# Cross-attention with routed experts: the weighing of the values issued behind the projections of each round

**Trace summary.** How to read it: one execution, slowest core, us unless ns; L and a number is a source line. 1 busy time by engine, 2 the same in 40 slices (tenths; PEclk the granted TensorE clock), 3 DMA queues, 4 the chain that set the end, 5 groups by cost and what they waited for, 6 DMA issues and landing times.

```text
span 502.5 us, 7077 instructions
## 1 busy us (share of the span) xinstructions
PE 464.5 (92%) x2540; PEld 289.3 (58%) x2540; DVE 415.4 (83%) x678; ACT 232.7 (46%) x320; POOL 150.2 (30%) x174
## 2 busy tenths in 40 slices
PE   0277989999999999999999999999999799999997
PEld 0267545555555555555555555556555366988875
DVE  5998989889879897989889798989879725678876
ACT  1556535556464645645474554655464321612000
POOL 4758950514223240523323250423223100000000
PEclk9878799999999999999999999999999999999999
DMA  8804032404422431433233233413222730000011
GB/s 197 254 21 43 1 33 73 43 24 41 106 42 23 105 33 32 43 95 51 24 73 56 42 33 96 42 32 40 38 43 22 196 98 22 23 0 1 2 42 42
DMA packets 36274, 28.00 MB, mean 56 GB/s; under 512 B 16745, under 2 KB 30065, under 8 KB 36241
## 3 DMA queue, kind: packets, MB, share of 16 engines
q0 software_dynamic: 6320, 8.53, 16.5%
q1 hardware_dynamic: 29920, 19.03, 12.9%
HBM read 17.98 MB, written 1.11 MB: 38 GB/s over the span
## 4 chain that ended last, share of the span: by engine, by line
PE 81%; DVE 10%; DMA 4%; issue 2%; ACT 1%; POOL 0%; SPq 0%; ACTq 0%; DVEq 0%
PE psum L982 21%; PE psum L969 18%; PE psum L953 9%; PE psum L930 9%; PE psum L1109 9%; PE psum L913 4%; PE psum L1018 3%; PE psum L991 3%; PE psum L1025 2%; DVE probs L587 2%; DVE bn L577 1%; DMA attn_T<-in_ctx_dram 1%; DVE probs L683 1%; DVE psum_acc L691 1%; DMA wo_sb<-in_L_xattn_Wo_dram 1%
## 5 line engine op out<-in xcount | busy, mean ns | idle before, releaser
L349 POOL DMA_DIRECT2D k_rot<-k_sin x128 | 113.8, 1387 | 228.8 <-DVE k_rot L652 228.8
L466 ACT ACTIVATE probs<-psum 128x1024 f32<-128x1024 f32 x128 | 128.0, 1030 | 26.1 <-PE psum L969 26.1
L982 PE MATMUL psum<-probs,v_sb 128*64 128x512 f32 x512 | 124.4, 606 | 0.4 <-issue 0.4
L683 DVE TENSOR_SCALAR probs<-probs 128x1024 f32<-128x1024 f32 x128 | 89.4, 705 | 39.8 <-ACT probs L466 39.0
L691 DVE TENSOR_TENSOR psum_acc<-psum_acc,probs 128x1024 f32<-128x1024 f32 x96 | 118.1, 1230 | 3.3
L982 PEld LDWEIGHTS psum<-probs,v_sb 128*64 128x64 f32 x512 | 31.1, 136 | 60.6 <-issue 57.9
L969 PE MATMUL psum<-q_hi,k_hi 64*128 64x512 f32 x256 | 58.1, 451 | 3.0 <-ACT probs L466 3.0
L969 PE MATMUL psum<-q_lo,k_hi 64*128 64x512 f32 x256 | 51.4, 398 | 0.0
L969 PE MATMUL psum<-q_hi,k_lo 64*128 64x512 f32 x256 | 51.1, 396 | 0.0
L447 ACT CAST k_hi<-k_rot 128x512 fp32r<-128x512 f32 x32 | 19.8, 620 | 44.6 <-DMA k_rot<-k_sin 44.6
L953 PE MATMUL psum<-wv_h,ctxT_h 128*128 128x256 f32 x128 | 40.0, 312 | 0.0
(11 more groups left out here) (139 smaller groups left out, 737.8 us busy)
## 6 DMA issues: line engine op xcount, KB each, us to landing
k_rot<-k_sin POOLq DMA_DIRECT2D x128, 64.0 KB, 3.1
rden_b<-rden_scratch SPq DMA_DIRECT2D x32, 128.0 KB, 2.8
attn_T<-in_ctx_dram SPq DMA_DIRECT2D x4, 512.0 KB, 7.1
wqk_raw<-in_L_xattn_Wq_dram SPq DMA_DIRECT2D x8, 256.0 KB, 3.2
wqk_raw<-in_L_xattn_Wkv_dram SPq DMA_DIRECT2D x8, 256.0 KB, 3.6
wv_raw<-in_L_xattn_Wkv_dram SPq DMA_DIRECT2D x8, 256.0 KB, 3.7
W_nat<-in_L_ffn_W_dram SPq DMA_DIRECT2D x1, 2048.0 KB, 11.3
x_sb<-in_x_dram SPq DMA_DIRECT2D x2, 512.0 KB, 5.0
```

Source lines behind the costliest of these rows:

```text
L349: pool.dma_start(k_rot[to, half, :], k_sin[of, half, :], accum_op=ALU.add).then_inc(k_swapped[half], 16)
L466: nc.scalar.activation(probs[:, c % P_SLOTS, :, :], scores[c % 2], ACT.Exp, scale=SCALE).then_inc(exp_done, 1)
L683: nc.vector.tensor_scalar(chunk(c), chunk(c), E_MIN, E_MAX, ALU.max, ALU.min).then_inc(clipped, 1)
L982: last = nc.tensor.matmul(o_ps[head_rows(h), :], v_sb[:, u // 2 % 2, j, at + h * DHEAD:at + (h + 1) * DHEAD], probs[:, c % P_SLOTS, h, :], ...
```

**Old kernel.**

| what | value |
|---|---|
| median of three runs | 504.5 us (503.78 to 506.24) |
| the profiled execution's own time, and its span | 504.5 us, 502.5 us |
| TensorE matmul busy | 464.5 us (92%) |
| VectorE busy | 415.4 us (83%) |
| ScalarE busy | 232.7 us (46%) |
| GpSimd busy | 150.2 us (30%) |

**Reference program.**

```python
# x: (2, 512, 256), ctx: (2, 1024, 256), HEADS 16, DHEAD 64, 8 experts
lat = layer_norm(_layernorm(x)); ctx = layer_norm(ctx_1024)
q = lat @ Wq; k, v = split(ctx @ Wkv)          # each (2, heads, tokens, 64)
k = apply_rope(k, cos, sin)
attn = softmax(clip(q @ k.T * DHEAD ** -0.5, -11, 11))
x = x + (attn @ v) @ Wo + bo
xt = _layernorm(x)
probs = softmax(xt @ wg); idx = argmax(probs)   # one expert for each token,
mask = one_hot(idx) * (place in expert < C)     # C = 1024 / 8 tokens at most
x = x + gate * (xt @ W[idx] + b[idx])
```

**Patch.** In TensorE's program, in every round of the attention loop, the two calls of `weigh_values` and the call of `sum_probs` (round 0 alone) move from ahead of the projection to behind it. In the last unit they so move behind `wo_whole`. No other engine's program changes, and no wait is added or taken away.

```diff
                     if c + 2 < ST * UNITS:
                         score(c + 2)
                         score(c + 3)
-                    weigh_values(c)
-                    weigh_values(c + 1)
-                    if jj == 0 and u > 0:
-                        sum_probs(u - 1)
                     if w < UNITS:
                         if jj == 0:
                             project_k(w, 0)
@@ -1072,6 +1068,10 @@
                         wo_whole(jj)
                     if jj >= 2 and group < GROUPS:
                         project_v(group, 2 * (u % 2) + jj - 2)
+                    weigh_values(c)
+                    weigh_values(c + 1)
+                    if jj == 0 and u > 0:
+                        sum_probs(u - 1)
             sum_probs(LAST)
```

**Outcome.** The edit cost 0.9% of the run time.

The kernel after takes 509.85 us (median of five runs, 508.77 to 510.24) against 504.5 us: ratio 1.009, 95% interval 1.0069 to 1.011. It is slower. Ratios in this text are taken over all runs of a comparison and differ a little from the quotient of the two medians (1.0106 here): fifteen runs of the kernel after are on record, 507.69 to 510.86 us, with a median of 509.25 us. The median of the five lies 0.05 us above the upper end of the range that was given, that of the fifteen inside it. By the ratio the change cost about 4.5 us. The profiled executions took 504.5 us before and 510.5 us after, with spans of 502.5 and 508.5 us; the trace after is thus of one of the slower runs.

What follows compares the result with a forecast made beforehand. TensorE, busy throughout the attention loop, was taken to set the time. The loop counted as neutral, and 504.5 us plus 2.8 us of work displaced in the last unit gave 507.3 us, range 504.6 to 509.8 us.

Steps and rivals of the forecast that it cites:

- The loop was forecast neutral: Attention loop: TensorE, busy 300.00 of 300.00 us from 90 to 390 us, loses no work, so the pace stays.
- the case for a faster kernel (501.3 us): Attention loop: two new hand-overs on TensorE each round come 0.1 us per round cheaper over 60 rounds; chance of faster 0.08.
- That no new wait would appear in the loop: Attention loop: projections come one weighing (1.94 us) earlier, yet no new wait appears.
- The tightest demand: Attention loop: K's second projection, needing rotated terms ready at 380.43 us, would start near 381.94 us, leaving about 1.5 us slack.
- That the load would be issued at the same point: Last unit: wo_sb's load, issued at 394.63 us and taking 5.65 us, is held by sync queue and VectorE order, both unmoved.
- The cost of the idle, 2.8 us: Last unit: weighing and sum (2.79 us) move behind the output projection; TensorE idles about 394.0 to 400.3 us, later work moves 2.8 us.
- The clock: Last unit: a longer idle could stretch the output projection's first call beyond 5.16 us (the next took 3.72); no size given.
- The load's time: Last unit: the load of wo_sb was taken to last 5.65 us.
- That the tail would give little back: Tail: only 1.05 us of TensorE idle there, so earlier statistics of the first half can return little.

**Why the prediction was right in its main mechanism and too small in its size.**

The main cause: in the last unit the output projection stands where the other units have a projection, and its first call waits for a weight, wo_sb, whose load is issued late. Before, TensorE filled 2.79 us of that wait with the weighing and the sum of the probabilities; after, it waits idle and does them afterwards. With that one round alone in the new order the kernel took 508.1 us, 1.0087 times the kernel before, where the whole change made 1.009 (509.85 against 504.5 us). With the old order in that round alone it took 506.68 us, 1.0026 times. With the same weight loaded some 9 us earlier and the new order everywhere, the kernel took 500.69 us, and the idle and the slow call were gone.

**The loop was forecast neutral: right for the steady units.** From unit 1 to unit 14 TensorE took 292.15 us before and 292.07 us after. With unit 0 and the last unit's first round in the old order and all between new, the ratio was 1.0002. The new order of hand-overs from call to call cost what the old one did, so the case for a faster kernel (501.3 us) fell.

**That no new wait would appear in the loop: wrong in unit 0.** The tightest demand, that of K's second projection on the rotated terms of the first, was given a slack of 1.5 us, read from unit 14, a steady unit. In the kernel after these terms end 0.20 us ahead of the round's first scores in unit 14, but 3.55 us behind them in unit 0, and there the wait of the projection grew from 0.2 to 2.0 us. Behind this wait the granted clock fell to 0.50 in three of the four traces with the new order in unit 0, though not in that of the kernel after. No lasting cost of it could be shown: the ratio fell from 1.0026 to 1.0002 when unit 0 too was put back, within the intervals, and whole loops of the two kinds took the same time in the traces.

**That the load would be issued at the same point: right.** It is issued 2.25 us behind the last unit's first scores before, 2.20 us after.

**The cost of the idle, 2.8 us: the term that was mis-sized.** The displaced work is indeed 2.79 us. The sum took nothing for the two terms beside it, which came to 3.03 us in the profiled run. That run (510.5 us) is one of the slower of the fifteen; by the ratio the whole change cost 4.5 us, so that about 1.7 us were missing. The range, up to 509.8 us, had room for them, but no term of the sum stood behind that room:

- The clock. The text said that a longer idle could stretch the call behind it, but put no time on it. The idle of 8.25 us took the granted clock to 0.50 (1.2 GHz), and the first output projection took 6.22 us, where it was 5.16 us before and is 3.72 us at full clock: 1.06 us more. These 1.06 us are the difference of two traces and no fixed price of the longer idle: with the old order in that round, the same call took 6.52 us behind an idle of 3.81 us in another trace. With 12 filler matmuls in the wait it took 3.72 us, and the kernel took 506.73 us.
- The load's time. The sum took its 5.65 us as fixed; it took 7.66 us in the profile after, which is 1.97 us more idle. In six traces it ran from 5.65 to 7.77 us. A wait that ends with a load passes each microsecond of that scatter on to the end. Whether the new order makes the load longer stays open.

**That the tail would give little back: right.** The last stretch, without idle and slow clock, was 105.19 us before and 105.04 us after.

What is not settled: a rest of about 0.3% ahead of the last unit (1.0026 with the last round put back, interval 0.9995 to 1.0057). The new order stood 1.2 us above the old one also with the early load (500.69 and 499.49 us), with overlapping intervals. The fall of the clock in unit 0 could hold it; no run tests that by itself.

**What to carry to other kernels.**

A change of order inside a loop whose engine is full cost nothing here in the steady rounds (292.07 against 292.15 us); look at the rounds that differ, the first and the last, and ask for each what the engine does while it waits. Work ahead of a wait that ends at a fixed time is free, and behind it is paid in full, so instructions that wait for a late load belong behind all work that does not need it. Better still, issue the load earlier, which here was worth 5 us (499.49 against 504.92 us) with the old order. When you price an idle of TensorE, add the slow clock behind it and the scatter of the load that ends it.

**What the runs showed of the hardware that was not expected.**

- The load of wo_sb (1 MB), with a load of 2 MB issued 0.57 or 0.58 us behind it, took 5.65, 5.75, 6.02, 6.32, 7.66 and 7.77 us in six traces of nearly the same program.
- What an idle costs in clock does not follow its length alone. An idle of 3.81 us ahead of the first output projection cost 2.80 us in that call (6.52 against 3.72 us, in the kernel with the first unit put back too), more than an idle of 8.25 us did (2.50 us); idles of 3.13 and 3.24 us cost 1.44 and 1.69 us. After the filler an idle of 2.97 us cost nothing, with the granted clock at 1.00 throughout.
- Nor do idles of one length have one effect: behind a wait of 2.03 us in the first unit the granted clock stayed at 1.00, behind waits of 1.98 and 2.02 us at the same place in two other traces it fell to 0.50 and 0.52 (mean of the 2 us from 70 us on), and the 26.0 to 26.1 us to the same point of the next unit compare with 24.52 us.
